# A post-norm decoder layer (linear attention, top-1 experts, shared expert) on 8 cores: stores on ScalarE's queue, reordered loads, reordered attention steps, padded DRAM rows

### What is the reference?

```python
# attention: 16 query heads, 4 key/value heads of 128, chunked, with decay per head
q, k = rope(x @ wq.T), rope(x @ wk.T);  v = x @ wv.T
def step(kv, inp):
    qi, ki, vi = inp
    scores = einsum('bhid,bhjd->bhij', qi, ki) * diag
    o = einsum(scores, vi) + einsum(qi * q_dec, kv)
    kv = blk * kv + einsum('bhjd,bhje->bhde', ki * k_dec, vi)
    return kv, o
x = layernorm(x + o @ wo.T)

# feed forward: every token goes to one of 8 experts, and to a shared one
logits = x @ router_w
expert_idx = argmax(logits);  score = sigmoid(max(logits))
xs = x * score
out = sum_e where(expert_idx == e, (silu(xs @ gate_w[e]) * (xs @ up_w[e])) @ down_w[e], 0)
shared = silu(x @ shared_gate_w) * (x @ shared_up_w) @ shared_down_w
x = layernorm(x + out + shared)      # x: (4, 4096, 2048) float32
```

### Which lines change?

The 96 stores to `y_s` are issued by ScalarE, six at a time after the six copies of a half step, and no longer by SyncE one by one. The first load of `hsb` waits only for the sixth bank of the last down step's first half and no longer stands behind 90 stores. In the last expert step the first three loads of `hT` 0 are asked for ahead of the stores to `he_s`, and the later `hT` loads are in another order. The first two loads of the residual rows `xres` are asked for after the attention outputs 60 and 61 and no longer after all 64. In each attention step VectorE still masks the scores first, but then does the rotation of the query before the four updates of the state, and no longer after them. The last chunk of the key/value weights is loaded in two halves. The rows of `pc_s` in DRAM are 2064 elements long instead of 2048, of which 2048 are used.

```diff
--- before.py
+++ after.py
@@ -139,7 +139,7 @@
     hq_s = dram("hq_s", [T, 512], BF16, "Internal")
     hs_s = dram("hs_s", [4, 128, 8192], BF16, "Internal")
     he_s = dram("he_s", [NG, 128, 8192], BF16, "Internal")
-    pc_s = dram("pc_s", [NPC, 128, 2048], BF16, "Internal")
+    pc_s = dram("pc_s", [NPC, 128, 2064], BF16, "Internal")
     y_s = dram("y_s", [NW * 128, 2048], BF16, "Internal")
 
     def at(name, off, width, dt=BF16, parts=128):
@@ -267,7 +267,7 @@
     s_own = sem("s_own")
     s_rtr = sem("s_rtr")
     s_part = [sem(f"s_part{i}") for i in range(4)]
-    s_wkb = sem("s_wkb")
+    s_wkb = [sem(f"s_wkb{i}") for i in range(2)]
     s_xw = [sem(f"s_xw{i}") for i in range(4)]
     s_xo = [sem(f"s_xo{i}") for i in range(4)]
     s_wq = [sem(f"s_wq{i}") for i in range(8)]
@@ -417,8 +417,8 @@
                 t.wait_ge(s_part[q], 16)
                 t.wait_ge(s_xw[q], 16)
                 for d0 in (0, 2):
-                    if q == 0 and d0 == 2:
-                        t.wait_ge(s_wkb, 16)
+                    if q in (0, 3) and d0 == 2:
+                        t.wait_ge(s_wkb[q // 3], 16)
                     for i in range(4):
                         b0 = i % 2 + 4 * (i // 2)
                         for d in (d0, d0 + 1):
@@ -968,7 +968,9 @@
                     v.wait_ge(pe_o, n - 1)
                 v.tensor_tensor(sT[n % 2][:, :], pb[n % 2][:, :], dgm[g % 2][:, :],
                                 ALU.mult).then_inc(dv_m, 1)
-                if n % 16 != 15:
+            if 1 <= s <= 64:
+                rope(s - 1)
+            if n >= 0 and n % 16 != 15:
                     v.wait_ge(pe_d, nupd(n) + 1)
                     v.wait_ge(ac_kv, n + 1)
                     if nupd(n) > 0:
@@ -980,8 +982,6 @@
                                                    pb[7][:, hh * 128:(hh + 1) * 128],
                                                    ALU.mult, ALU.add)
                     m.then_inc(dv_u, 1)
-            if 1 <= s <= 64:
-                rope(s - 1)
 
 
         def ln_small(i, r, base):
@@ -1425,13 +1425,20 @@
         for c in range(3):
             a.wait_ge(s_hst[c], 16 * 31)
         for j in range(8):
-            for m in range(12):
-                n = 512 if m < 11 else 256
-                sm_, cnt = pair_done(16 + j, m)
-                a.wait_ge(sm_, cnt)
-                if j >= 1:
-                    a.wait_ge(s_ys[m // 6], 96 * j)
-                a.copy(yst[m][:, 0:n], pb[m % 6][:, 0:n]).then_inc(ac_y, 1)
+            for p in range(2):
+                for m in range(6 * p, 6 * p + 6):
+                    n = 512 if m < 11 else 256
+                    sm_, cnt = pair_done(16 + j, m)
+                    a.wait_ge(sm_, cnt)
+                    if j >= 1:
+                        a.wait_ge(s_ys[p], 96 * j)
+                    a.copy(yst[m][:, 0:n], pb[m % 6][:, 0:n]).then_inc(ac_y, 1)
+                for m in range(6 * p, 6 * p + 6):
+                    n = 2 if m < 11 else 1
+                    a.wait_ge(ac_y, 12 * j + m + 1)
+                    a.dma_start(bass.AP(y_s, 2 * m * 128 * 2048 + j * 256,
+                                        [[2048, 128], [128 * 2048, n], [1, 256]]),
+                                ap(yst[m], 512, 0, [[256, n], [1, 256]])).then_inc(s_ys[p], 16)
 
         for i in range(16):
             r = i % 2
@@ -1455,14 +1462,17 @@
 
             for q in itertools.islice(ahead, n):
                 j, k = PCL[q]
-                g.dma_start(pc_s.ap()[q, :, :], wsrc(j, k)).then_inc(s_pc, 16)
+                g.dma_start(pc_s.ap()[q, :, 0:2048], wsrc(j, k)).then_inc(s_pc, 16)
 
         g.dma_start(wkv[0][:, 0:2048], wkv_d.ap()[0, :, 0:2048]).then_inc(s_part[0], 16)
         g.dma_start(xw[0][:, :], xw_d.ap()[0, :, :]).then_inc(s_xw[0], 16)
-        g.dma_start(wkv[0][:, 2048:4096], wkv_d.ap()[0, :, 2048:4096]).then_inc(s_wkb, 16)
+        g.dma_start(wkv[0][:, 2048:4096], wkv_d.ap()[0, :, 2048:4096]).then_inc(s_wkb[0], 16)
         for i in range(1, 4):
             g.dma_start(xw[i][:, :], xw_d.ap()[i, :, :]).then_inc(s_xw[i], 16)
-            g.dma_start(wkv[i][:, :], wkv_d.ap()[i, :, :]).then_inc(s_part[i], 16)
+            if i < 3:
+                g.dma_start(wkv[i][:, :], wkv_d.ap()[i, :, :]).then_inc(s_part[i], 16)
+        g.dma_start(wkv[3][:, 0:2048], wkv_d.ap()[3, :, 0:2048]).then_inc(s_part[3], 16)
+        g.dma_start(wkv[3][:, 2048:4096], wkv_d.ap()[3, :, 2048:4096]).then_inc(s_wkb[1], 16)
         for i in range(4, 16):
             if i < 7:
                 g.wait_ge(pe_kx, i - 3)
@@ -1565,7 +1575,7 @@
             if k in PCK[j]:
                 if j == 16 and k == 0:
                     g.wait_ge(s_pc, 16 * NPC)
-                src = pc_s.ap()[PCL.index((j, k)), :, :]
+                src = pc_s.ap()[PCL.index((j, k)), :, 0:2048]
             g.dma_start(ch[c % 24][:, :], src).then_inc(s_ch[c % 24], 16)
 
         def gather(w):
@@ -1719,6 +1729,14 @@
                 y.wait_ge(pe_q, 48)
             y.dma_start(o_t[i % 4][:, :], o_s.ap()[i, :, :]).then_inc(s_back[i % 4], 16)
 
+        def xr_load(i):
+            if i >= 2:
+                y.wait_ge(dv_pr, 4 * (i - 1))
+            else:
+                y.wait_ge(dv_q, 64)
+            y.dma_start(xres[i % 2][:, :], xt_d.ap()[i * 128:(i + 1) * 128, :]
+                        ).then_inc(s_xr[i % 2], 16)
+
         for n in range(64):
             g, tt = n // 16, n % 16
             y.wait_ge(ac_o, n + 1)
@@ -1730,17 +1748,9 @@
                 gt_load(n // 16 + 2)
             if 52 <= n < 56:
                 o_load(n - 52)
-
-        def xr_load(i):
-            if i >= 2:
-                y.wait_ge(dv_pr, 4 * (i - 1))
-            else:
-                y.wait_ge(dv_q, 64)
-            y.dma_start(xres[i % 2][:, :], xt_d.ap()[i * 128:(i + 1) * 128, :]
-                        ).then_inc(s_xr[i % 2], 16)
-
-        xr_load(0)
-        xr_load(1)
+            if n in (60, 61):
+                xr_load(n - 60)
+
         for i in range(16):
             y.wait_ge(ac_x1, i + 1)
             y.dma_start(x1_s.ap()[i * 128:(i + 1) * 128, :], x1b[i % 2][:, :]
@@ -1778,6 +1788,7 @@
             if q == 0:
                 if w4 == 0:
                     y.wait_ge(pe_w, 11 * 15 + 6)
+                    y.wait_ge(s_hst[0], 16 * 30)
                 elif w4 == 1:
                     y.wait_ge(pe_ch, 256)
                 elif w4 == 2:
@@ -1788,7 +1799,10 @@
                     y.wait_ge(dv_s, 16 + NU)
                     y.wait_ge(s_hss[0], 16 * 6)
                     y.wait_ge(s_hss[1], 16 * 6)
-                y.wait_ge(s_hst[w4 % 3], 16 * 31)
+                if w4 >= 1:
+                    y.wait_ge(s_hst[w4 % 3], 16 * 31)
+            if q == 3 and w4 == 0:
+                y.wait_ge(s_hst[0], 16 * 31)
             n = 512 if w4 < 5 else 384
             nf = 4 if w4 < 3 or q < 3 else 3
             run = [[1, nf * 512]] if n == 512 else [[512, nf], [1, n]]
@@ -1805,6 +1819,9 @@
             for n in between(j):
                 if n % 4 == 3 and n < 40:
                     hs_store(n // 4)
+            if j == 15:
+                for q in range(3):
+                    h_load(0, q)
             for g4 in range(3):
                 he_store(NG * j + g4)
             for g in hq_groups(j, 1):
@@ -1812,37 +1829,34 @@
             for n in after(j):
                 if n % 4 == 3 and n < 40:
                     hs_store(n // 4)
-        for w4 in range(2):
-            for q in range(4):
-                h_load(w4, q)
+        h_load(1, 0)
+        h_load(1, 1)
+        h_load(0, 3)
+        h_load(1, 2)
+        h_load(1, 3)
         for q in range(4):
             h_load(2, q)
         hs_store(10)
-        for q in range(4):
-            for w4 in range(3, 5):
-                h_load(w4, q)
-            if q == 0:
-                hs_store(11)
-        for q in range(4):
-            h_load(5, q)
+        h_load(3, 0)
+        h_load(4, 0)
+        hs_store(11)
+        h_load(3, 1)
+        h_load(4, 1)
+        h_load(5, 0)
+        for q in (2, 3):
+            h_load(3, q)
+            h_load(4, q)
+            h_load(5, q - 1)
+        h_load(5, 3)
 
         def hs_load(b):
             if b >= 2:
                 y.wait_ge(pe_fd, 16 * (b - 1))
             y.dma_start(hsb[b % 2][:, :], hs_s.ap()[b, :, :]).then_inc(s_hsl[b % 2], 16)
 
-        for pp in range(12 * 8):
-            j, m = pp // 12, pp % 12
-            n = 2 if m < 11 else 1
-            if pp == 90:
-
-                y.wait_ge(pe_w, 11 * 23 + 6)
-                hs_load(0)
-            y.wait_ge(ac_y, pp + 1)
-            y.dma_start(bass.AP(y_s, 2 * m * 128 * 2048 + j * 256,
-                                [[2048, 128], [128 * 2048, n], [1, 256]]),
-                        ap(yst[m], 512, 0, [[256, n], [1, 256]])).then_inc(s_ys[m // 6], 16)
-
+        y.wait_ge(pe_w, 11 * 23 + 6)
+        hs_load(0)
+        y.wait_ge(pe_ch, 384)
         for b in range(1, 4):
             hs_load(b)
```

### What does the profiler show before the change?

The page is one execution under the profiler, slowest core; times in us unless marked ns, Lnnn a source line. Parts: engine busy times, 40 slices in busy tenths (PEclk is TensorE's granted clock), DMA queues, the critical chain, the costliest instruction groups (busy, mean ns, idle before and its releaser), DMA issues.

```text
span 2611.0 us, 46837 instructions; the slowest of 8 cores (2588.0 to 2611.0 us)
## 1 busy us (share of the span) xinstructions
PE 2462.8 (94%) x16766; PEld 1567.2 (60%) x16766; DVE 728.9 (28%) x1622; ACT 589.5 (23%) x1107; POOL 504.2 (19%) x758
## 2 busy tenths in 40 slices
PE   6999999988999999999999999999997989977997
PEld 2444444434454467777777777777775868853443
DVE  1642677753443311111111111111110000002764
ACT  0010455542444121122121111111120111100211
POOL 1010455540000231111111111111110112210221
PEclk9999999998999999999999999999998999988998
DMA  8999787795776769999999999999889999995752
GB/s 150 156 151 114 127 134 134 114 190 166 186 191 149 165 146 176 172 175 177 174 174 181 176 171 163 166 174 171 149 234 263 226 213 227 227 179 151 243 180 109
DMA packets 161639, 452.06 MB, mean 173 GB/s; under 512 B 25232, under 2 KB 79504, under 8 KB 154000
## 3 DMA queue, kind: packets, MB, share of 16 engines
q0 software_dynamic: 81120, 346.10, 74.2%
q1 hardware_dynamic: 80304, 102.96, 13.1%
HBM read 645.47 MB, written 105.55 MB: 288 GB/s over the span
## 4 chain that ended last, share of the span: by engine, by line
PE 78%; DMA 11%; SPq 5%; DVE 3%; ACT 2%; issue 1%; POOL 0%; DVEq 0%; ACTq 0%; POOLq 0%
PE pb L779 27%; PE pb L751 12%; PE pb L570 8%; PE pb L875 7%; PE pb L527 6%; SPq L1842 5%; PE pb L637 4%; DMA y_s<-yst 4%; PE pb L454 4%; PE pb L456 4%; DMA ch<-eg 3%; DMA wkv<-wkv 2%; PE pb L862 1%; DMA hT<-he_s 1%; DMA sgw<-su 1%
## 5 line engine op out<-in xcount | busy, mean ns | idle before, releaser
L779 PE MATMUL pb<-ch,xsT 128*128 x5888 | 666.9, 273 | 4.1 <-DVE xsT L1175 1.9
L779 PEld LDWEIGHTS pb<-ch,xsT 128*128 x5888 | 570.9, 98 | 76.6 <-issue 5.8
L779 PE MATMUL pb<-ch,hT 128*128 x2944 | 337.0, 276 | 47.1 <-ACT yst L1434 30.8
L779 PEld LDWEIGHTS pb<-ch,hT 128*128 128x128 bf16 x2944 | 287.0, 99 | 96.8 <-issue 59.9
L751 PE MATMUL pb<-xsT,sgw 128*128 128x512 bf16 x1536 | 336.5, 379 | 3.4 <-DMA sgw<-su 1.6
L1204 DVE SCALAR_TENSOR_TENSOR hb<-pb,scS,sge 128x128 bf16<-128x128 f32 x368 | 99.0, 344 | 609.6 <-ACT sge L1381 609.1
L751 PEld LDWEIGHTS pb<-xsT,sgw 128*128 128x128 bf16 x1536 | 149.2, 98 | 181.5 <-issue 7.2
L570 PE MATMUL pb<-wo,o_t 128*128 128x512 bf16 x992 | 224.3, 382 | 13.9 <-DVE pre L1014 13.9
L527 PE MATMUL pb<-xT,wq 128*128 128x512 bf16 x1024 | 230.9, 379 | 0.9 <-DVE t L949 0.3
L1569 POOL DMA_DIRECT2D ch<-eg x256 | 136.6, 538 | 457.3 <-PE pb L779 400.5
L875 PE MATMUL pb<-dw,hsb 128*128 128x512 bf16 x896 | 193.5, 379 | 0.0
(11 more groups left out here) (181 smaller groups left out, 2213.5 us busy)
## 6 DMA issues: line engine op xcount, KB each, us to landing
ch<-eg POOLq DMA_DIRECT2D x256, 512.0 KB, 29.7
pc_s<-ed POOLq DMA_DIRECT2D x72, 512.0 KB, 7.7
ch<-pc_s POOLq DMA_DIRECT2D x72, 512.0 KB, 16.7
ch<-ed POOLq DMA_DIRECT2D x56, 512.0 KB, 19.0
xres<-xt SPq DMA_DIRECT2D x16, 1024.0 KB, 8.6
y_s<-yst SPq DMA_DIRECT2D x88, 128.0 KB, 19.4
he_s<-hst SPq DMA_DIRECT2D x78, 128.0 KB, 10.4
hT<-he_s SPq DMA_DIRECT2D x18, 512.0 KB, 19.1
```

The costliest lines, as they stand in the source:

```text
L779: m = t.matmul(pb[i // 2][:, o:o + 256], lhs(w, k), cols(w, c), start=k == 0 and i % 2 == 0, stop=k == 15, skip_group_check=True)
```

### What were the times without the change?

| | |
|---|---|
| time, median of 3 runs | 2621.8 us (2617.79 to 2676.14) |
| profiled execution, its own time | 2612.51 us |
| its span, slowest core | 2611.0 us (cores: 2588.0 to 2611.0) |
| granted clock by core | 0.979 to 0.982 |
| TensorE matmuls busy | 2462.8 us (94%) |
| VectorE, ScalarE, GpSimd busy | 728.9, 589.5, 504.2 us |
| chain that ended last | PE 78%, DMA 11%, SyncE's queue 5%, VectorE 3%, ScalarE 2% |
| packets on the software queue | 74.2% of the 16 DMA engines' time |
| packets on the hardware queue | 13.1% |

### What happened to the run time?

New time over old: 0.9879, so faster.

The changed kernel takes 2588.1 us at the median (2579.3 to 2771.2, 4 runs) against 2619.8 us (2614.7 to 2676.1, 4 runs): ratio 0.9879, 95% interval 0.9843 to 0.9915, or about 32 us less (the interval spans 22 to 41 us). The highest time of each range is a slow execution (in the changed kernel the cores of one die show a granted clock of 0.90 to 0.92 in it), and the ratio, the profiles and every time of the experiments leave such executions out; the others took 2579.3, 2582.6 and 2593.6 us against 2614.7, 2617.8 and 2621.8 us. The profiled execution took 2579.3 us; its slowest core has a span of 2577.8 us, and the granted clock is 0.980 to 0.984, against 0.979 to 0.982 before.

What follows compares the result with a forecast made beforehand. TensorE was taken as the bound, its matmuls busy for 94% of the span. Waits worth 44 us plus about 5 in the down projection made 49, less 7 gave 42 us: 2580 us, 2553 to 2613 in 8 of 10 cases.

Steps and rivals of the forecast that it cites:

- 7 us taken off: Whole kernel: part of the 49 us is given back, since earlier loads meet full DMA engines; 7 us deducted.
- VectorE's order in the attention loop: Attention: rotation ahead of four state updates has queries ready for the score matmul; about 12 of 15.5 us back.
- The earlier load of the residual rows: Output projection's residual sum: rows asked for some three attention steps earlier; about 8 of 13.9 us back.
- The earlier load of hsb: Ahead of the shared down projection: load no longer behind 90 stores; about 12 of 15.4 us back.
- The stores on ScalarE's queue: Down projection, 30.8 us of waits for ScalarE's copies: another queue for the stores gains about 5 us.
- The doubt: Down projection: another queue makes the same bytes in the same small pieces, so at most a few microseconds.
- The feared opposite: Down projection: six 5 us store issues hold ScalarE, TensorE waits near 100 us more; 2678 us. Over 2% slower: 0.06.
- The hT loads: Down projection's start: loads before the last he_s stores, fewer ahead of quarter 0 of hT 2; about 10 of 14.5 us.
- The key/value stage: Key/value weights: splitting the last chunk is worth about 2 of 9.0 us.
- The padded rows: Rows of pc_s in DRAM: the padding was taken as neutral, with no gain or loss.

### Why the prediction held, and which of its terms did not

The forecast was 42 us less, 2580 us; the kernel got about 32 us faster (2588.1 against 2619.8 us, ratio 0.9879, interval 0.9843 to 0.9915). The direction and the bound were right: TensorE's matmuls are untouched and only its waits shrank. The sum was made of six terms and 7 us taken off. Four of the terms were too large, by some 29 us in all; that the total missed by only about 10 us is owed to the 7 us taken off, to two terms that were too small by about 7 us, and in part to luck.

**The main cause is VectorE's order in the attention loop.** With the rotation of the query ahead of the four state updates, the score matmul no longer waits for the query: 16 waits of 15.4 us in all fall to 1.2 us. Done alone in the kernel before, this order took 17.3 us off attention and output projection, and the whole kernel to a ratio of 0.9934 (interval 0.9913 to 0.9955); undone in the changed kernel, it put 17.4 us back (18.7 us if the two stages are added on each core before the median is taken). I had put it at 12 us. It is about half of the timed gain.

**The earlier load of the residual rows: 8 us forecast, 2.7 us alone.** The load had been moved ahead by three attention steps. The step that failed was to subtract the lead of the load from the wait, as if it landed as fast as before and hurt nobody. The load was asked for about 8 us earlier, but into DMA engines that were busy with four weight blocks wo of the output projection. In the kernel after, the wait for the residual sum (12.7 us at the median core) is gone and a wait for kvb, the state's copy that the last attention steps read, of 8.6 us stands in front of it. The chain of waits on the slowest core names what it really waits for, start and duration in us:

```profile
532.76 29.41 DMA o_s<-ost
```

The store of an attention output was issued at 532.8 us and took 29.4 us to land. ScalarE needs its buffer, sits 11.7 us, and so copies the state for TensorE late. One wait is for the load of the residual rows and the other for a store, but both transfers are held up by the same blocks wo: together they are 12.7 us before and 8.6 us after, and which of the two rows the wait shows up in changes with small things. The faster loop alone already puts 3.2 us into the row of kvb. With a quarter of the wo bytes both waits were zero and the two stages 11.3 us shorter: this is a wait for bytes, and an earlier request wins little against it.

The Trainium skill says under "DMA: Bandwidth & Descriptors", section "Issuing engines are not separate DMA queues", that transfers started by ScalarE, SyncE or GpSimd run on the same 16 DMA engines and interleave. By that, large loads from GpSimd's queue delay small stores from SyncE's, and the traces agree: the stores landed 17.4 us after their issue at the median beside full wo blocks, and 4.7 us beside quarter blocks.

**The earlier load of hsb: 12 us forecast, nothing gained.** The wait for it ahead of the shared down projection (12.3 us) did go, but in the same place TensorE now waits 18.7 us for ScalarE's last copies of results. On four cores these copies begin right after an issue of a store on ScalarE itself, of 13.8 to 20.8 us, and on the other four once a store has landed. The step that failed was to take the wait that the trace names as the only one there. The chain of the kernel after, slowest core, in the last down steps (start, us; ACTq is ScalarE's issue of a store):

```profile
2237.10 21.72 PE pb L779 x176
...
2263.00 14.66 ACTq L1439
2277.75 12.00 ACTq L1439
2289.83 43.70 DMA y_s<-yst
```

Two issues take 27 us and the landing 44 us, while the 16 loads of the shared down weights and the 2 MB of hsb, now asked for at 2280.2 us, move through the same engines. With the stores back on SyncE and the hsb load late again, the wait is one for hsb, 12.2 us, and the stage is 1.6 us longer, far less than its spread over the cores (about 10 to 20 us). Which of the two, the early hsb load or the down weights, makes the last stores late was not run apart.

**The stores on ScalarE's queue: 5 us forecast, nothing that can be measured.** The doubt was right, that another queue moves the same bytes. The waits for copies in the down steps are 23.8 instead of 30.5 us, and the one behind them is 6.4 us longer; together 42.5 against 42.8 us. With the stores and the first hsb load put back alone, the stage from the last shared gate/up matmul to the first shared down matmul took 393.3 us and not 391.7 us.

The feared opposite, ScalarE held by its own issues, did come, but not at its price of 100 us. The six issues of a half step took over 20 us in 37 of 128 half steps on the eight cores, and 46 us at most; one issue took up to 21.2 us, against 15.8 us at most on SyncE's queue in the kernel before. Of 333 us that TensorE waited for copies on the eight cores, 260 us ended right behind ScalarE's own issues. In the kernel before nothing did; there 203 of 237 us ended right behind the landing of a store. So what the fear had wrong, as far as the traces show, was to add the two: the wait for issues took the place of the wait for landings, and the sum stayed. Why the two come out equal was not run apart. The working of the fear was off as well: 30 us of issues against 20 us of a half step is 10 us more per half step, not 7, so its own premise gives 140 us over 14 half steps.

By the same section of the Trainium skill, starting transfers from several engines at once saves only the time in which a sequencer starts them. The trace agrees as far as the transfers go, since the stage hardly changed (391.7 against 393.3 us); the starting time was not saved here but moved to ScalarE, 0.87 us at the median on its queue and 0.89 us on SyncE's.

**The hT loads: 10 us forecast, 3.7 us of wait gone (14.3 to 10.6 us).** The first loads do come earlier (on the slowest core the first is issued 11 us ahead of the last he_s store and no longer 2 us behind it), but the down projection's first k also needs quarter 0 of hT 2, whose place holds tokens until the third gate/up piece from the end has read them. The chain before:

```profile
1949.37 6.92 PE pb L751 x32
...
1956.40 27.84 DMA hT<-he_s
```

and after:

```profile
1919.83 6.92 PE pb L751 x32
1926.86 26.14 DMA hT<-he_s
```

The load starts 0.1 us after the same matmul (L751) in both kernels; only its time in the queue fell by 1.7 us on these cores. And hardly fewer loads stand ahead of it, where the forecast counted on that: in program order they are the same eight, and on the slowest cores six of them were still under way when it was issued before, and five after. The step missed the wait that the load itself has.

**The smaller terms.** The key/value stage is 3.5 us shorter (forecast 2 us); four more kernels with the split last chunk have 261.6 to 264.4 us, and two without it 266.1 and 267.4 us. The split was not run alone. The padded rows were called neutral. They turn each of 72 casts from 16 packets into 128, and with them attention and output projection were 2.7 us shorter, which is not told from nothing; their effect on the whole time was not settled.

Taken together: 17.3 us by the order, about 3 us by the residual rows, 3.5 us in the key/value stage, 3.7 us of the wait for hT, up to 3 us by the pad. That is 27 to 30 us; the stage medians of the trace give 29 us, and the timed difference is 32 us. Only the first of these terms is clear of the scatter by a timed interval.

### What carries over to other kernels?

A wait for a computed value (the rotated query behind four updates that nobody wanted yet) can be taken at its full size from the trace; a wait for a transfer can't, where the DMA engines are full: there count the bytes that must land by then, and ask what is second in line. Before moving a load, look at what its issue waits for and at the waits right before and behind its own; the moved stores and the earliest load of hsb only changed the name of a wait here, and two other early loads won about a third of what was forecast for them. Stores that are moved to an engine that also computes hold that engine while they are issued: sum the issues over a step, as their median of 0.9 us says nothing of the 46 us that six took at worst. With eight cores in a trace, cut it at the same matmuls on each and compare medians: that put two opposite edits of the same lines at 17.3 and 17.4 us (17.5 and 18.7 us with the stages added on each core first), where the whole time scatters by 10 us. It does not help where the cores themselves differ by 13 to 20 us, as in the down projection.

### What was not expected of the hardware?

A cast from DRAM to DRAM of 512 KB went in 16 packets while both sides were contiguous and in 128 when the destination's rows had a pad of 32 bytes, at the same bytes in all. The issue of a store of 128 KB took between 0.4 and 15.8 us on SyncE's queue in the kernel before and between 0.4 and 21.2 us on ScalarE's in the changed one, and the copies that stand behind such an issue in ScalarE's program had to wait for its end. Stores of 128 KB near the end of attention landed after 4.7 us at the median with 2 MB of wo to be loaded around them and after 17.4 us with 8 MB.
